# Local and remote attention computed pair of heads by pair of heads, with each step's value products placed before the next projection

**Profile.** How to read it: one execution, slowest core, us unless ns; L and a number is a source line. 1 busy time by engine, 2 the same in 40 slices (tenths; PEclk the granted TensorE clock), 3 DMA queues, 4 the chain that set the end, 5 groups by cost and what they waited for, 6 DMA issues and landing times.

```text
span 2908.0 us, 36076 instructions; the slowest of 8 cores (2784.8 to 2908.0 us)
## 1 busy us (share of the span) xinstructions
PE 2098.2 (72%) x12083; PEld 1212.1 (42%) x12083; DVE 944.7 (32%) x3084; ACT 461.0 (16%) x935; POOL 748.6 (26%) x745
## 2 busy tenths in 40 slices
PE   5699556565665656565204999999999999999941
PEld 5684333333333333333102546455444555455410
DVE  1114454554454545445431112212121222222212
ACT  0000021111111111112001303021212222222105
POOL 2000000000000000000235445555555655554510
PEclk9999756565665656565556999999999999999975
DMA  9520500000001000000007668878787989897836
GB/s 168 124 88 17 116 19 19 19 19 19 19 19 30 17 28 19 19 19 19 12 1 134 97 106 135 133 138 133 134 142 139 147 143 146 137 150 124 138 72 195
DMA packets 109028, 243.71 MB, mean 84 GB/s; under 512 B 51450, under 2 KB 51962, under 8 KB 107458
## 3 DMA queue, kind: packets, MB, share of 16 engines
q0 software_dynamic: 91648, 184.04, 39.2%
q1 hardware_dynamic: 16914, 55.27, 5.9%
q10 hardware_dynamic: 288, 2.10, 0.2%
HBM read 614.17 MB, written 47.65 MB: 228 GB/s over the span
## 4 chain that ended last, share of the span: by engine, by line
PE 63%; DVE 16%; issue 8%; DMA 7%; another core or an unknown queue 2%; ACT 2%; DVEq 1%; SPq 0%; ACTq 0%; POOLq 0%
PE pb L669 20%; PE pb L694 20%; PE pb L966 4%; PE pb L844 3%; PE pb L1010 3%; PE pb L875 3%; DVE Pt L1153 3%; PE pb L919 2%; PE pb L1030 2%; DMA x_in<-x_comb 2%; DMA out<-yb 2%; DVE comb L1146 2%; DVE stat L1164 2%; PE pb L1004 1%
## 5 line engine op out<-in xcount | busy, mean ns | idle before, releaser
L669 PE MATMUL pb<-xT,ring 128*128 128x512 bf16 (+3 forms) x4096 | 591.2, 305 | 41.5 <-ACT hT L709 24.5
L694 PE MATMUL pb<-ring,hT 128*128 128x512 bf16 x2624 | 572.7, 380 | 11.8 <-issue 11.7
L669 PEld LDWEIGHTS pb<-xT,ring 128*128 128x128 bf16 x4096 | 349.8, 99 | 278.7 <-issue 58.5
L709 ACT ACTIVATE hT<-pb,b1t 128x512 bf16<-128x512 f32 (+3 forms) x512 | 252.1, 533 | 898.7 <-PE pb L669 754.8
L694 PEld LDWEIGHTS pb<-ring,hT 128*128 128x128 bf16 x2624 | 256.9, 98 | 324.3 <-issue 20.3
L576 POOL DMA_INDIRECT ring<-w,widx x256 | 255.3, 997 | 424.7 <-PE pb L669 151.8
L759 DVE COPY ring<-ring 128x2048 bf16<-128x2048 bf16 x256 | 179.9, 723 | 483.5 <-DMA ring<-w,widx 474.2
L1293 POOL DMA_DIRECT2D x1b<-x_tc x16 | 8.5, 534 | 1108.7 <-DVE x_tc L1199 1108.7
L585 POOL DMA_INDIRECT ring<-w,widx x256 | 267.3, 1044 | 88.9 <-issue 66.8
L1252 ACT ACTIVATE Pt<-pb 128x384 bf16<-128x384 f32 x256 | 122.1, 491 | 533.8 <-PE pb L978 533.5
L993 PE MATMUL pb<-Vroll,Pt 128*128 128x65 bf16 x768 | 83.7, 234 | 152.8 <-DVE comb L1168 109.7
(11 more groups left out here) (189 smaller groups left out, 1813.3 us busy)
## 6 DMA issues: line engine op xcount, KB each, us to landing
x_in<-x_comb SPq DMA_DIRECT2D x34, 512.0 KB, 3.6
x_tc<-x_comb SPq DMA_DIRECT2D x16, 512.0 KB, 3.6
x1s<-x_tc SPq DMA_DIRECT2D x16, 512.0 KB, 2.7
ring<-w,widx POOLq DMA_INDIRECT x512
yb<-x1s SPq DMA_DIRECT2D x16, 512.0 KB, 4.3
out<-yb SPq DMA_DIRECT2D x16, 512.0 KB, 5.0
x1b<-x_tc POOLq DMA_DIRECT2D x16, 256.0 KB, 3.7
wq_t<-wq POOLq DMA_DIRECT2D x1, 2048.0 KB, 33.7
```

Of the source, the lines that this page charges most:

```text
L669: ins = e.matmul(PB[bk][:, 0:n], ring[s][:, j * 2048 + kc * 256 + fi * 128: j * 2048 + kc * 256 + fi * 128 + 128], xt[:, kc * 768 + col:kc ...
L694: ins = e.matmul(PB[bk][:, :], hT[:, ft * 768 + b * 128:ft * 768 + (b + 1) * 128], ring[b // XS[g]][:, j * 2048 + f4 * 512:j * 2048 + (f4 ...
L709: e.activation(hT[:, ft * 768 + col:ft * 768 + col + n], PB[2 + 2 * s + ft % 2][:, 0:n], AF.Gelu, bias=b1t[g % 2][:, s * 32 + ft:s * 32 + ...
```

**Timings so far.**

| what | value |
|---|---|
| time, median of 3 runs | 2873.71 us (2866.74 to 2910.51) |
| span of the profiled execution, slowest of 8 cores | 2908.0 us (its cores 2784.8 to 2908.0 us) |
| TensorE matmul busy | 2098.2 us, 72% |
| VectorE busy | 944.7 us, 32% |
| ScalarE busy | 461.0 us, 16% |
| GpSimd busy | 748.6 us, 26% |
| chain of work that ended last: TensorE, VectorE, issue, DMA | 63%, 16%, 8%, 7% |

**Task.**

```python
# layer 0, post-layernorm; x is (4, 4096, 1024), 16 heads of 64, window 256
Q, K, V = x @ wq, x @ wk, x @ wv                       # by heads
local = softmax(mask(Q K^T / 8)) V                     # keys j-255..j of each query, by head
GQ = x @ wgq                                           # 8 latent heads of 64
GK, GV = pool64(x @ wgk), pool64(x @ wgv)              # means of 64 tokens: 64 latents
rem = (softmax(mask(GQ GK^T / 8)) GV) @ r_out_w        # a query sees chunks n <= s // 64
gl, gr = sigmoid(Q . gate_local_w), sigmoid(Q . gate_remote_w)     # by token and head
x = layernorm(x + (gl * local + gr * rem) @ w_out)
# then the expert layer, which the change leaves alone
x = layernorm(x + top2_of_8_experts(x))                # 1024 -> 4096 -> 1024, gelu
```

**Change tried.** The attention of `before.py` is rewritten from the input's layout to the layernorm; routing and experts stay as they are.

- The host hands x over transposed (features on partitions), in 17 blocks of 256 tokens; the DMA converts 9 of them (halo and own) to bf16 in SBUF, and the other 8 pass through two buffers for the pooling, which is now a `reduce_sum` on VectorE.
- V of all 18 tiles comes first and stays in SBUF. Then the heads go by pairs. Pair 0's Q, K and gates (10 items) stand alone; for b = 1 to 7, the 18 key steps of pair b - 1 are interleaved with the items of pair b (10, and EXTRA[b] more: latent queries, latent keys and values, and `GVbd @ ro`, the product of latent values and output weights). For b = 8 the steps of pair 7 are interleaved with the latent scores and their sums.
- A step s takes one tile of 128 keys against the up to 384 queries that see it, for both heads of the pair: two matmuls of 384 columns with 64 rows each, one Exp of 768 columns, one mask multiply over the two edge tiles of both heads. Behind the scores of step s stand the value products of query tile s - 3 (six matmuls of 65 columns), and then the items. The results of two query tiles and two heads are handled together by three VectorE instructions.
- Latent scores are kept transposed (latents on partitions), masked by a matmul and summed by a matmul with ones; GpSimd multiplies by the reciprocals.
- PSUM evictions are shared by ScalarE (even items) and VectorE (odd items).
- The last stage, by tiles of 128 tokens, holds the remote product (8 matmuls of 512 columns), the gates, 8 bf16 transposes, the output projection (16 matmuls of 512 columns), residual and layernorm, 8 f32 transposes, and the router; the tiles overlap: `rem(i + 1)`, `out_proj(i)`, `x1_columns(i - 1)`, `comb_columns(i + 1)`, `router(i - 2)`.

The diff, cut to its core:

```diff
+NKT = NT + 2
+NPAIR = 8
+NP = 6
+EXTRA = (0, 0, 0, 2, 8, 6, 6, 4, 0)
+GQ0 = (0, 0, 0, 0, 0, 0, 6, 12)
...
+def base(b):
+    return 36 + 10 * b + sum(EXTRA[:b])
+
+
+def n_items(b):
+    return 10 + EXTRA[b]
+
+
+def cut(b, s):
+    return n_items(b) * s // NKT
...
+            for tt in range(NKT):
+                if tt % 2 == 0:
+                    e.wait_ge(d_x[tt // 2], 16)
+                for nh in range(2):
+                    k = 2 * tt + nh
+                    if k >= 2:
+                        e.wait_ge((s_pj, v_pj)[k % 2], k // 2)
+                    for kc in range(8):
+                        if tt == 0 and kc % 4 == 0:
+                            e.wait_ge(d_wv[2 * nh + kc // 4], 16)
+                        ins = e.matmul(PJ[nh][:, :], xTv[:, tt // 2, kc, (tt % 2) * 128:(tt % 2) * 128 + 128],
+                                       wv_t[:, nh * 4096 + kc * 512:nh * 4096 + (kc + 1) * 512],
+                                       start=(kc == 0), stop=(kc == 7))
+                    ins.then_inc(t_pj, 1)
+
+            def item(b, i):
+                k = base(b) + i
+                bank = PJ[k % 2]
+                e.wait_ge((s_pj, v_pj)[k % 2], k // 2)
+                if i < 8:
+                    if i == 0:
+                        e.wait_ge(d_wq[b % 2], 16 * (b // 2 + 1))
+                    if i == 4:
+                        e.wait_ge(d_wk[b % 2], 16 * (b // 2 + 1))
+                    w, n = (wq_t, wk_t)[i // 4][b % 2], i % 4
+                    for kc in range(8):
+                        ins = e.matmul(bank[:, :], w[:, kc * 128:(kc + 1) * 128],
+                                       xTv[:, 2 * n + 1:2 * n + 3, kc, :],
+                                       start=(kc == 0), stop=(kc == 7))
+                elif i == 8:
+                    e.wait_ge(s_pj, base(b) // 2 + 2)
+                    e.wait_ge(v_pj, base(b) // 2 + 2)
+                    if b == 0:
+                        e.wait_ge(d_wg, 16)
+                    for t in range(NT):
+                        ins = e.matmul(bank[:, 4 * t:4 * t + 4], QT[b % 2][:, t * 128:(t + 1) * 128],
+                                       wg[:, 4 * b:4 * b + 4], start=True, stop=True)
+                elif i == 9:
+                    for kc in range(8):
+                        ins = e.matmul(bank[:, 0:256], wk_t[b % 2][:, kc * 128:(kc + 1) * 128],
+                                       xTv[:, 0, kc, :], start=(kc == 0), stop=(kc == 7))
...
+                ins.then_inc(t_pj, 1)
+
+            def scores(b, s):
+                p = b - 1
+                g = NKT * p + s
+                if s == 0:
+                    e.wait_ge(s_pj, base(b) // 2)
+                    e.wait_ge(v_pj, base(b) // 2)
+                if g >= 2:
+                    e.wait_ge(s_ex, g - 1)
+                lo, hi, c0, n = q_range(s)
+                for h in range(2):
+                    ins = e.matmul(S_ps[g % 2][:, h * 512 + c0:h * 512 + c0 + n],
+                                   KT[p % 2][64 * h:64 * h + 64, s * 128:(s + 1) * 128],
+                                   QT[p % 2][64 * h:64 * h + 64, lo * 128:(hi + 1) * 128],
+                                   start=True, stop=True)
+                ins.then_inc(t_s, 1)
+
+            def values(p, q):
+                u = 8 * p + q // 2
+                e.wait_ge(v_mk, NKT * p + q + 3)
+                if q % 2 == 0 and u >= 2:
+                    e.wait_ge(v_pv, u - 1)
+                for h in range(2):
+                    col = ((q % 2) * 2 + h) * 65
+                    for r in (2, 1, 0):
+                        kt = q + 2 - r
+                        ins = e.matmul(PV[u % 2][:, col:col + 65],
+                                       P[(NKT * p + kt) % NP][:, h * 384 + r * 128:h * 384 + (r + 1) * 128],
+                                       V[:, kt * 1040 + (2 * p + h) * 65:kt * 1040 + (2 * p + h + 1) * 65],
+                                       start=(r == 2), stop=(r == 0))
+                ins.then_inc(t_pv, 1)
+
+            def latent_scores(i):
+                n, c = i // 4, i % 4
+                if i == 0:
+                    e.wait_ge(s_pj, base(8) // 2)
+                else:
+                    e.wait_ge(s_lx, i)
+                e.matmul(PJ[0][:, :], attc[:, A_MC + n * 128:A_MC + (n + 1) * 128],
+                         attc[:, A_E:A_E + 512], start=True, stop=False)
+                e.matmul(PJ[0][:, :], GKbd[:, c * 128:(c + 1) * 128],
+                         LP[:, c * 2048 + n * 512:c * 2048 + (n + 1) * 512],
+                         start=False, stop=True).then_inc(t_l, 1)
+
+            def latent_sums(i):
+                n, c = i // 4, i % 4
+                e.wait_ge(s_lx, i + 1)
...
+            for i in range(n_items(0)):
+                item(0, i)
+            e.wait_ge(v_one, 2)
+            for b in range(1, 9):
+                for s in range(NKT):
+                    scores(b, s)
+                    if s == 0 and b > 1:
+                        values(b - 2, 15)
+                    if s >= 3:
+                        values(b - 1, s - 3)
+                    if b < 8:
+                        for i in range(cut(b, s), cut(b, s + 1)):
+                            item(b, i)
+                    else:
+                        if s < 16:
+                            latent_scores(s)
+                        if 1 <= s < 17:
+                            latent_sums(s - 1)
+            values(7, 15)
...
+            def out_proj(t):
+                e.wait_ge(s_ct, t + 1)
+                if t:
+                    e.wait_ge(v_add, 2 * t)
+                else:
+                    e.wait_ge(s_ex, NKT * NPAIR)
+                    e.wait_ge(d_wo, 16)
+                for hf in range(2):
+                    for kc in range(8):
+                        ins = e.matmul(PB[hf], cTt[t % 2][:, kc * 128:(kc + 1) * 128],
+                                       wo_t[:, kc * 1024 + hf * 512:kc * 1024 + (hf + 1) * 512],
+                                       start=(kc == 0), stop=(kc == 7))
+                    ins.then_inc(t_wo, 1)
...
+            rem(0)
+            comb_columns(0)
+            for i in range(NT + 2):
+                if i + 1 < NT:
+                    rem(i + 1)
+                if i < NT:
+                    out_proj(i)
+                if 1 <= i <= NT:
+                    x1_columns(i - 1)
+                if i + 1 < NT:
+                    comb_columns(i + 1)
                 if i >= 2:
+                    router(i - 2)
...
+            def edges(b, s):
+                g = NKT * (b - 1) + s
+                e.wait_ge(s_ex, g + 1)
+                Pv = P[g % NP][:, :].rearrange("p (h r c) -> p h r c", h=2, r=3)
+                tri = attc[:, A_TRI:A_TRI + 256]
+                if s < 2:
+                    e.tensor_tensor(Pv[:, :, 2, :], Pv[:, :, 2, :], bc(tri[:, 128:256], 1, [128, 2, 128]),
+                                    ALU.mult).then_inc(v_mk, 1)
+                elif s >= NT:
+                    e.tensor_tensor(Pv[:, :, 0, :], Pv[:, :, 0, :], bc(tri[:, 0:128], 1, [128, 2, 128]),
+                                    ALU.mult).then_inc(v_mk, 1)
+                else:
+                    e.tensor_tensor(Pv[:, :, 0:3:2, :], Pv[:, :, 0:3:2, :],
+                                    bc(tri.rearrange("p (r c) -> p r c", r=2), 1, [128, 2, 2, 128]),
+                                    ALU.mult).then_inc(v_mk, 1)
+
+            def results(p, q):
+                u = 8 * p + q // 2
+                j = u % 2
...
+                e.reciprocal(rc, PV[j][:, 0:260].rearrange("p (m c) -> p m c", c=65)[:, :, 64]).then_inc(v_rc, 1)
+                e.wait_ge(v_rc, u + 1)
...
+            def sums(i):
+                e.wait_ge(t_su, i + 1)
+                if i >= 2:
+                    e.wait_ge(g_ln, i - 1)
+                e.reciprocal(rcp[i % 2][:, :], PJ[1][:, :]).then_inc(v_ls, 1)
+
...
+            for b in range(1, 9):
+                for s in range(NKT):
+                    edges(b, s)
+                    if s == 0 and b > 1:
+                        results(b - 2, 15)
+                    if s >= 3 and s % 2 == 0:
+                        results(b - 1, s - 3)
+                    if b < 8:
+                        for i in range(cut(b, s), cut(b, s + 1)):
+                            if i % 2:
+                                item(b, i)
+                    elif 1 <= s < 17:
+                        sums(s - 1)
...
+            results(7, 15)
...
+            def weights(b, s):
+                g = NKT * (b - 1) + s
+                e.wait_ge(t_s, g + 1)
+                if g >= NP:
+                    p0, s0 = (g - NP) // NKT, (g - NP) % NKT
+                    e.wait_ge(t_pv, 16 * p0 + min(s0, 15) + 1)
+                lo, hi, c0, n = q_range(s)
+                e.activation(P[g % NP][:, :].rearrange("p (h c) -> p h c", h=2)[:, :, c0:c0 + n],
```

(147 more changed lines are left out.)

941 lines of the change are left out of this document (359 added, 582 removed).

**Forecast.** A chain from engine to engine was taken to bound the old attention. Loads and pair 0, seven pairs, last pair and final stage made 665 us for 1425 us, so 2114 us; plus 26 us, 2140 us, range 2050 to 2250 us.

**Outcome.** The kernel now needs 28.4% less time.

The changed kernel takes 2046.76 us (median of 4 runs, 2042.31 to 2056.49) where the kernel before takes 2892.11 us in the same rounds (2866.74 to 2968.78): the ratio is 0.7156, 95% interval [0.7108, 0.7204]. Executions in which one die ran at a lower clock are left out of the ratio, which is therefore not the quotient of these two medians, and of the comparisons; where an experiment has two times in place of a median, the other two were of that kind.

What follows compares the result with a forecast made beforehand.

Steps and rivals of the forecast that it cites:

- a chain from engine to engine: Old attention loop: engines wait on each other in turn, ScalarE idling 534 us before its Exp, TensorE busy 61%.
- the value products' 153 us behind VectorE: Old attention loop: the value products stand behind VectorE for 153 us, cited as part of what bounds it.
- Loads, V and pair 0: Start of the new attention: 14.7 MB of loads take 95 us and hide the V products; pair 0's items add 17 us.
- Seven pairs: New attention's middle: projections 111, extra items 28, scores 38, value products 73, together 250 us; 300 us with waits and lower clock.
- The allowance of about 50 us: Seven pairs' stage: a fifth added for waits on Exp and mask and for lower-clock stretches, from 250 to 300 us.
- Last pair with the latent scores: New attention, after the seven pairs: 18 steps at about 3.5 us each, 63 us.
- Last stage: End of the new attention: 16 tiles at 12 us (matmuls 5.2, router 3.6, transposes about 3), 190 us.
- The sum: Whole new attention: 665 us in place of 1425 us, 760 us less, giving 2114 us before the reserve.
- a reserve of 26 us: Added to the 2114 us for start and hand-over between the attention's stages.
- The way to the other side: New attention: TensorE at 1.2 GHz, 144 steps in series, some 3 us more each; attention 1530, kernel 2980 us; slower: chance 0.01.

**Why the prediction was right, and where its sum was off.**

**The main cause.** The kernel takes 28% less time mainly because TensorE no longer waits in a chain from engine to engine in the attention, and runs at a higher granted clock for it. Its idle time in the attention fell from 510 to 120 us, 390 us of a gain of 808 us on the two profiled cores. In the changed kernel the value products wait only for the mask of the step before, a projection stands in between in 96 of 126 steps, and the last stage overlaps three tiles. With the value products made to wait for the mask of their own step and the last stage done tile by tile, the same instructions took 2504 and 2510 us instead of 2047 us: 473 us of the attention's gain of about 810 us went away, 227 + 16 us in the pairs and 232 us in the last stage. Of the 473 us, 306 were idle time of TensorE and 167 the same matmuls taking longer, as the granted clock fell from 0.93 to 0.72 in the pairs and from 0.95 to 0.71 in the last stage when the idle time came in. The tile-by-tile order is the old kernel's; the wait for the own step's mask is stricter than the old one in its heads, so the 227 + 16 us show what such a chain costs the changed kernel, and not exactly what it cost the old one. The clock follows from the waits, and alone it gives less: when the old kernel's waits were filled with idle matmuls, its loop ran at 0.88 instead of 0.60 and the kernel took 3.7% less time, 115 us of a loop of 1089 us.

**The rest: TensorE's own work, in part.** Even with both waits put back the attention ended at 1075 us, against 1411 us before. Of these 335 us 250 are TensorE's busy time (901 us before, 651 us in that run, 483 us in the changed kernel). Part of it is work that the change took off TensorE, such as pooling, f32 transposes and half of the remote product's matmuls (128 in place of 256), and part is that the old loop ran at a grant of 0.60 where that run had 0.71 to 0.72 in its two long stages. No run separates the two.

The Trainium skill ("TensorE: Matmul & The Clock Gate", Part 1) has 512-column matmuls follow each other every 426.7 ns at 1.2 GHz and every 215.7 ns at 2.4 GHz. The trace agrees: eight remote matmuls in a row took 1.90 us in the changed kernel at a granted clock of 1.00 (8 x 216 ns and the last one's way out), and 3.59 us at 0.50 in the tile-by-tile version (8 x 427 ns and the same).

**What bounds the old kernel: right for the larger part.** The prediction named a chain from engine to engine, with ScalarE and VectorE between TensorE's links, and cited the value products' 153 us behind VectorE. In the old loop of 1089 us TensorE idled 429 us. Some 276 us of them stood in front of the tile's other steps (transposes, latent products, output projection, router, projections), which is that chain. The 153 us in the heads are mostly another thing: 110 of them are waits for results, the heads follow each other every 1.06 us whether the granted clock is 0.50 or, with the waits filled by idle matmuls, 0.89, and what fills that time is VectorE's four instructions of each head (mask 0.35, reciprocal 0.16, gate 0.16, scaled sum 0.28 us, and the gaps between them).

**Loads, V and pair 0: right.** The loads that hide V's matmuls and pair 0's ten items were put at 95 + 17 = 112 us; V ended at 89 us and pair 0 at 107 us.

**Seven pairs: forecast 300 us, measured 266 us.** The mis-sized term is the value products, priced at 0.109 us each from a loop at a grant of 0.59, 73 us for 672. At full clock six of them passed in 0.19 us (201.95 to 202.14 us in TensorE's timeline), 0.03 us each, or some 22 us for all. With that price the forecast's work is 199 us; TensorE was busy 218 us at a grant of 0.93 and idle 47 us, 37.5 of these for masks. The allowance of about 50 us for waits and for a lower clock together compares with these 47 + 19 us.

**Last pair with the latent scores: forecast 63 us, measured 77 us (373 to 450).** Each of 18 steps had been put at 3.5 us without a row for its longest instruction. It is a VectorE reciprocal of 128x512 that takes 3.35 us, where a copy of that shape takes 0.69 us. Its 16 starts lie 4.6 us apart on average (375.0 to 444.7 us), TensorE waits 36 us for it, VectorE is busy 67 of 74 us, and TensorE's granted clock is 0.52.

**Last stage: forecast 190 us, measured 153 us.** The router was priced at 3.6 us per tile, its cost at half clock; at full clock its 16 weight matmuls took 1.74 us, and the transposes, put at about 3 us without a row, took 1.3 us. A tile cost 8.7 us instead of 12. The matmuls of 512 columns were right (5.3 us against 5.2).

**The sum.** The attention was put at 665 us with a reserve of 26 us, and took 603 us. That is 88 us of the 93 us between the forecast of 2140 us and 2046.8 us, so the median came out 3 us under the lower end of the range. The 62 us are 5 + 34 + 37 us priced too high and 14 us too low, which hid a part of the error. What failed is the mixture of prices: projections were priced at full clock, but value products and router at what they cost in a loop granted 0.59; and the reciprocal had no price.

**The way to the other side** of the forecast, a slower kernel at 2980 us, needed each step to wait out Exp, mask and result and TensorE to stay at 1.2 GHz. In the changed kernel the grant was 0.93 and 0.95 in the two long stages. Even with the value products waiting for their own step's mask and the tiles done in turn it was 0.71 to 0.72 there and the kernel took 2507 us.

**What the placing of the value products does.** With them moved behind the projection item the pairs took 23 us less and the kernel 2016 us; waits for masks fell from 41.5 to 18.3 us. So the order named in the change is a small cost inside a large gain.

**What stays open.** The 335 us that the two waits do not account for were not taken apart by runs. Pooling on TensorE accounts for 24 to 31 us of them, measured by leaving 224 of its 512 matmuls out; by then TensorE waited for the loads, so what all of them cost together with the old layout of the loads is not known. By stage, the old loop began at 322 us, where the changed kernel has V and pair 0 ready at 107 us and projects the other pairs later. The strongest untested candidate in the loop is VectorE's work on the heads: the attention has 703 VectorE instructions instead of 2300 and VectorE is busy 333 us instead of 609. A run of the changed kernel with its results handled head by head would have priced it. The others are the smaller remote product and the transposes, now in bf16 or done by the host. That is argued from the traces and not shown by a run.

**What to carry to other kernels.**

Count what TensorE can do between the instruction that feeds another engine and the one that needs its answer; where that is shorter than the answer's chain (here Exp 0.81 + mask 0.42 us and the way from engine to engine), move independent work there first: here the idle time also took the clock, from 0.93 to 0.72. Check too whether one engine's own instructions set the pace of a loop, as VectorE's did in the old heads at 1.06 us each; there the higher clock and the filled waits changed nothing, and fewer instructions of that engine are the thing to try. Price small matmuls at the clock that the new stage will have, by busy time per instruction in a dense stretch, and not by a group's mean in a stage full of waits. Look for the longest instruction of each new kind (here a reciprocal over 512 columns) before putting a number on its stage.

**What was not expected of the hardware.**

- A reciprocal on VectorE took some 6 ns per column: 3354 ns for 128x512 f32, 553 ns for 128x64, 176 ns for 128x4, while a copy or conversion of 128x512 took 692 ns.
- Two score matmuls that use 64 rows each (rows 0 to 63 of the operands for one head, 64 to 127 for the other) and 384 columns took 0.27 us from the first start to the next group's start (201.68 to 201.95 us). One after the other, at the 216 ns per 512 columns of this trace, they would by estimate have taken 0.32 us.
- On five cores of the kernel before the first 204 us show a granted clock of 0.51 to 0.60 and on three others 1.00, and the f32 pooling matmuls of two columns took the same on both: 345 ns (core 3) and 348 ns (core 5).
